# Rotary embedding without the swap matmul, and a last stage that finds x already added: a routed attention kernel

### What does this kernel compute?

```python
xn = layernorm(x)                                   # x: (2, 2048, 256)
q, k, v = split(xn @ w_qkv + b_qkv)                 # 16 heads of 16
q, k = rope(q), rope(k)                             # [t1*cos - t2*sin, t1*sin + t2*cos]
o = softmax(q @ (k / 4).T) @ v
attn = o @ w_out + b_out
idx = argmax(xn @ sign(tile_sigs).T)                # one of 8 per token
ffn = xn @ W[idx] + b[idx]
out = x + attn + ffn
```

### Which lines change?

- The channels of q and k are reordered on the host in the weights: each tensor's first block holds the first halves of all heads, its second block the second halves. The swap matmul goes away: the partner of a channel lies on the same partition in the other block.
- VectorE makes both products from PSUM, adding the bias in the same instruction, into four buffers, and adds or subtracts across the two blocks. The tables of cos and sin are kept for 2048 positions, in two copies with the q and the k scale in them, made by ScalarE group by group.
- v and the routing scores are copied by ScalarE instead of VectorE. The bias of v is not added to v but goes once through the output projection into the output bias row.
- Loads of a head's rows take two runs of 8 rows instead of one of 16.
- x is loaded near slot 29 of the second stage into the tile that the gather writes, GpSimd adds the bias row, and the gather adds on top. The third stage has one VectorE addition a tile, eight PSUM buffers, denominators moved from ScalarE's queue, and waits for the last normalisation by quarters.

```diff
...
-    rope = np.stack([np.tile(np.concatenate([cos, cos]), (heads, 1)),
-                     np.tile(np.concatenate([-sin, sin]), (heads, 1))]).astype(np.float32)
+    rope = np.stack([np.tile(cos, (H, 1)), np.tile(sin, (H, 1))]).astype(np.float32)
...
-            def add_bias(i, s):
-                n, m = i * BODY + s, s % MB
-                act.wait_ge(qk_mm, n + 1)
-                act.wait_ge(swap_mm, n + 1)
-                act.wait_ge(qcos_done, n + 1)
-                nc.scalar.activation(qk_sb[s % 2][:], qk_ps[s % 2][:], ACT.Identity, bias=bqk[:, m:m + 1],
-                                     scale=qk_scale[:, m:m + 1]).then_inc(qk_done, 1)
+            def scale_tables(G):
+                own = slice(G * GROUP, (G + 1) * GROUP)
+                for a in range(2):
+                    for table in (cos_sb, sin_sb):
+                        last = nc.scalar.activation(table[:, a, own], table[:, 1, own], ACT.Copy, scale=qk_scale[:, a * KD:a * KD + 1])
+                last.then_inc(tables_scaled, 1)
...
+            def take_v(i, s):
+                n = i * BODY + s
+                act.wait_ge(v_mm, n + 1)
+                nc.scalar.copy(v_sb[:, bass.ds(n, 1), :].rearrange("p a d -> p (a d)"), v_ps[s % 2][:, 0:D])
+                nc.scalar.copy(gate[:, n, :], v_ps[s % 2][:, D:VN]).then_inc(v_done, 1)
...
-                if exists(i, s - 2):
-                    hi_part(i, s - 2)
+                if exists(i, s - 4):
+                    hi_part(i, s - 4)
...
+                if s % MB == 1 and group(i, s) + 1 < GROUPS:
+                    scale_tables(group(i, s) + 1)
...
-            def cos_product(i, s):
...
-                nc.gpsimd.tensor_tensor(qcos[s % 2][:], qk_sb[s % 2][:], cos_sb[:, bass.ds(G * GROUP, GROUP)],
-                                        ALU.mult).then_inc(qcos_done, 1)
...
+            def products(i, s):
+                n, G, m = i * BODY + s, group(i, s), s % MB
+                if m == 0 and G < GROUPS:
+                    dve.wait_ge(tables_scaled, G + 1)
+                dve.wait_ge(qk_mm, n + 1)
+                if n >= MB:
+                    dve.wait_ge(roped_done, n - MB + 4)
+                own = bass.ds(G % GROUPS * GROUP, GROUP)
+                nc.vector.scalar_tensor_tensor(qcos[m][:], qk_ps[m][:], bqk_raw[:, m:m + 1], cos_sb[:, m // KD, own],
+                                               ALU.add, ALU.mult).then_inc(qcos_done, 1)
+                nc.vector.scalar_tensor_tensor(qsin[m][:], qk_ps[m][:], bqk_raw[:, m:m + 1], sin_sb[:, m // KD, own],
+                                               ALU.add, ALU.mult).then_inc(qsin_done, 1)
+
             def rope_sum(i, s):
...
-                nc.vector.tensor_tensor(qsin[s % 2][:], sw_ps[s % 2][:], sin_sb[:, bass.ds(G * GROUP, GROUP)],
-                                        ALU.mult).then_inc(qsin_done, 1)
...
+                other, sign = (m + 1, ALU.subtract) if m % 2 == 0 else (m - 1, ALU.add)
+                dve.wait_ge(qcos_done, n + 1)
+                dve.wait_ge(qsin_done, n + 1 + (m % 2 == 0))
+                if n >= 2:
                     dve.wait_ge(lo_done, n - 1)
-                nc.vector.tensor_tensor(roped[s % 2][:], qcos[s % 2][:], qsin[s % 2][:], ALU.add).then_inc(roped_done, 1)
+                nc.vector.tensor_tensor(roped[s % 2][:], qcos[m][:], qsin[other][:], sign).then_inc(roped_done, 1)
...
                 if exists(i, s - 1):
-                    take_v(i, s - 1)
-                    rope_sum(i, s - 1)
+                    products(i, s - 1)
+                if exists(i, s - 3):
+                    rope_sum(i, s - 3)
...
-            def swap_halves(i, s):
...
-                nc.tensor.matmul(sw_ps[s % 2][:], swap_sb[:], qk_sb[s % 2][:], start=True, stop=True).then_inc(swap_mm, 1)
...
+                if slot == X_AT:
+                    sp.wait_ge(vh_done, SLOTS)
+                    for g in range(X_PARTS):
+                        sp.dma_start(ffn_sb[:, g * XT:(g + 1) * XT, :], x_tiles[:, g * XT:(g + 1) * XT, :]).then_inc(x_back[g], 16)
...
+            for g in range(X_PARTS):
+                own = ffn_sb[:, g * XT:(g + 1) * XT, :]
+                pool.wait_ge(x_back[g], 16)
+                nc.gpsimd.tensor_tensor(own, own, bout_row[:].unsqueeze(1).broadcast_to([P, XT, D]), ALU.add).then_inc(biased_x, 1)
...
-                nc.gpsimd.indirect_dma_start(ffn_sb[:, n, :], None, y_dram,
-                                             bass.IndirectOffsetOnAxis(row_of[:, n:n + 1], 0)).then_inc(back_in, 16)
+                nc.gpsimd.indirect_dma_start(ffn_sb[:, n, :], None, y_dram, bass.IndirectOffsetOnAxis(row_of[:, n:n + 1], 0),
+                                             compute_op=ALU.add).then_inc(back_in, 16)
...
-    BUFS = 4
...
+    BUFS = 8
...
         def _(pool):
-            for n in range(TILES):
-                if n == TURN:
-                    normalise(pool, nc, LAST // GROUP_HEADS, o_t, rden_t, o_moved, rden_in, normed)
-                pool.wait_ge(x_in[n % TURN], 16 * (n // TURN + 1))
-                nc.gpsimd.tensor_tensor(x_sb[n % TURN][:], x_sb[n % TURN][:], bout_row[:], ALU.add).then_inc(xb_done, 1)
+            normalise(pool, nc, LAST // GROUP_HEADS, o_t, rden_t, o_moved, rden_in, normed)
...
+            for n in range(TILES):
+                if n == 3:
+                    take_rden(dve, nc, LAST, LAST % HEAD_BUFS, den, rden, o_moved, rden_done, rden_out)
                 dve.wait_ge(y_mm, n + 1)
                 if n >= BUFS:
...
+                    dve.wait_ge(y_out[n % BUFS], 16 * (n // BUFS))
+                nc.vector.tensor_tensor(y_sb[n % BUFS][:], y_ps[n % BUFS][:, 0:D], rest_sb[:, n, :], ALU.add).then_inc(y_done, 1)
...
```

More of the change, by code:

```diff
@@ L138, in routed_attention_kernel @@
         ident_h = keep("ident_h", [P, P], F16)
-        stage_a(nc, x, w_qkv, b_qkv, w_out, b_out, sigs_t, bqk_cols, rope, ident, swap, rank, dispatch, token_id,
+        stage_a(nc, x, w_qkv, b_qkv, w_out, b_out, sigs_t, wqk_cols, bqk_cols, bv_cols, rope, ident, rank, dispatch, token_id,
                 units, own_head, parts_dram, fold_dram, xn_dram, v_sb, onehot, ident_sb, ident_h, wout_sb, bout_row, dispatch_sb,
@@ L153, in routed_attention_kernel, with load_stacks, rows @@
         normed = top.enter_context(nc.semaphore("normed"))
-        stage_b(nc, ffn_w, ffn_b, parts_dram, fold_dram, xn_dram, id_dram, y_dram, v_sb, ffn_sb, o_t, rden_t, o_acc, den, rden,
+        stage_b(nc, x, bout_row, ffn_w, ffn_b, parts_dram, fold_dram, xn_dram, id_dram, y_dram, v_sb, ffn_sb, o_t, rden_t, o_acc, den, rden,
                 o_moved, rden_done, rden_out, rden_in, normed, rden_dram, onehot, ident_sb, ident_h,
                 dispatch_sb, id_sb, q_st, k_st, f_st, stack_in, vh, shift, ones, before, chunk_max, exp_scale)
-        stage_c(nc, x, out, o_t, rden_t, o_acc, den, rden, o_moved, rden_done, rden_out, rden_in, normed, rden_dram,
-                ffn_sb, wout_sb, bout_row)
+        stage_c(nc, out, o_t, rden_t, o_acc, den, rden, o_moved, rden_done, rden_out, rden_in, normed, rden_dram,
+                ffn_sb, wout_sb)
 def folded(qt):
     return qt % 4 != 0
-def load_stacks(sp, parts_dram, fold_dram, q_st, k_st, f_st, signal, row, b):
+def load_stacks(sp, parts_dram, fold_dram, q_st, k_st, f_st, signal, h, b):
+    def rows(dram, a, which, h, cols):
+        return dram[a, which * D:(which + 1) * D].rearrange("(e h d) n -> e h d n", e=2, h=H)[:, h, :, cols]
     for first in (0, HALF):
@@ L170, in load_stacks @@
             to = slice(first + r * DH, first + (r + 1) * DH)
-            sp.dma_start(q_st[to, :], parts_dram[qa, bass.ds(row, DH), b * L:(b + 1) * L]).then_inc(signal, 16)
-            sp.dma_start(k_st[to, :], parts_dram[ka, bass.ds(row + D, DH), b * L:(b + 1) * L]).then_inc(signal, 16)
+            own = slice(b * L, (b + 1) * L)
+            sp.dma_start(q_st[to, :], rows(parts_dram, qa, 0, h, own)).then_inc(signal, 16)
+            sp.dma_start(k_st[to, :], rows(parts_dram, ka, 1, h, own)).then_inc(signal, 16)
             if first == 0:
-                sp.dma_start(f_st[to, :], fold_dram[ka, bass.ds(row, DH), b]).then_inc(signal, 16)
+                sp.dma_start(f_st[to, :], rows(fold_dram[:, :, b], ka, 0, h, slice(0, 2 * QCOLS))).then_inc(signal, 16)
 def take_rden(dve, nc, slot, u, den, rden, o_moved, rden_done, rden_out):
@@ L192, in move_o, with move_den @@
         sp.dma_start(o_t[first:first + DH, g, c * 512:(c + 1) * 512], o_acc[a][VW * c:VW * c + DH, :]).then_inc(o_moved[a], 16)
-        sp.dma_start(den[a][VW * c:VW * (c + 1), :],
+def move_den(engine, slot, o_acc, den, o_moved):
+    a = slot % 2
+    for c in range(QC):
+        engine.dma_start(den[a][VW * c:VW * (c + 1), :],
                      o_acc[a][VW * c + DH:VW * c + DH + 1, :].rearrange("a (p n) -> a p n", p=VW)).then_inc(o_moved[a], 16)
@@ L217, in normalise, with stage_a @@
     for c in range(QC):
[L218 to L223, removed]
```

(165 more changed lines are left out.)

87 lines of the change are left out of this document (24 added, 63 removed).

### Where does the old version spend its time?

How to read it: one execution, slowest core, us unless ns; L and a number is a source line. 1 busy time by engine, 2 the same in 40 slices (tenths; PEclk the granted TensorE clock), 3 DMA queues, 4 the chain that set the end, 5 groups by cost and what they waited for, 6 DMA issues and landing times. The chain is left out here.

```text
span 1551.4 us, 39552 instructions
## 1 busy us (share of the span) xinstructions
PE 1452.7 (94%) x13111; PEld 472.1 (30%) x13111; DVE 1254.9 (81%) x2719; ACT 1270.4 (82%) x1574; POOL 359.3 (23%) x457
## 2 busy tenths in 40 slices
PE   6997999999999899989999899989998999999997
PEld 3553222222222222222222222222222222233225
DVE  5777899798888788878888788878887888888607
ACT  4653179899999899989999799979998999999980
POOL 5986036100110031100110031001100211000707
PEclk9998589899999999999999999989999999999998
DMA  6544201311322122211322132223211123110416
GB/s 219 177 131 153 53 2 38 77 46 46 66 66 49 45 55 55 61 29 52 66 62 50 44 66 66 49 51 65 62 47 33 44 61 62 35 38 17 115 27 208
DMA packets 83528, 104.17 MB, mean 67 GB/s; under 512 B 31301, under 2 KB 65749, under 8 KB 82530
## 3 DMA queue, kind: packets, MB, share of 16 engines
q1 hardware_dynamic: 67104, 66.89, 16.8%
q0 software_dynamic: 10512, 29.44, 7.6%
q10 hardware_dynamic: 5682, 4.95, 1.2%
HBM read 71.93 MB, written 24.42 MB: 62 GB/s over the span
## 5 line engine op out<-in xcount | busy, mean ns | idle before, releaser
L1179 ACT ACTIVATE probs<-st_ps 128x1024 f32<-128x1024 f32 x1024 | 1018.4, 1038 | 29.6 <-PE st_ps L1403 13.4
L1206 DVE TENSOR_REDUCE chunk_max<-wide_ps 128x1 f32<-128x512 f32 x1276 | 847.6, 686 | 182.3 <-PE wide_ps L1389 171.9
L1418 PE MATMUL o_ps<-probs,vh 128*32 128x256 f32 x8192 | 664.7, 397 | 34.8 <-issue 18.2
L1403 PE MATMUL st_ps<-q_st,k_st 51*128 51x512 f16 x2048 | 643.4, 388 | 0.0
L1389 PE MATMUL wide_ps<-k_st,q_st 48*128 48x512 f16 x1276 | 468.3, 396 | 8.2 <-DVE chunk_max L1206 2.3
L1145 ACT ACTIVATE apart_abs<-wide_ps 128x512 f32<-128x512 f32 x384 | 232.7, 606 | 132.8 <-PE wide_ps L1389 108.4
L1389 PE MATMUL wide_ps<-f_st,q_st 48*128 48x512 f16 x768 | 304.7, 398 | 8.8 <-DVE chunk_max L1206 7.0
L1418 PEld LDWEIGHTS o_ps<-probs,vh 128*32 128x32 f32 x8192 | 162.3, 108 | 393.2 <-issue 331.4
L1212 DVE CUSTOM_DVE_ANT_0 fold_sum<-wide_ps,apart_abs 128x512 bf16<-128x512 f32 x384 | 261.6, 681 | 5.5 <-PE wide_ps L1389 3.2
L1389 PEld LDWEIGHTS wide_ps<-k_st,q_st 48*128 48x128 f16 x1276 | 115.6, 93 | 323.5 <-issue 201.3
L1087 POOL COPY vh<-v_sb 128x256 f32<-128x256 f32 x32 | 12.5, 396 | 807.7 <-ACT o_acc L1165 804.4
(11 more groups left out here) (141 smaller groups left out, 762.5 us busy)
## 6 DMA issues: line engine op xcount, KB each, us to landing
q_st<-qk_parts SPq DMA_DIRECT2D x192, 64.0 KB, 2.6
k_st<-qk_parts SPq DMA_DIRECT2D x192, 64.0 KB, 2.6
qk_parts<-parts SPq DMA_DIRECT2D x16, 512.0 KB, 3.0
ffn_sorted<-y_tile SPq DMA_DIRECT2D x40, 128.0 KB, 2.0
xn<-xn_sb SPq DMA_DIRECT2D x8, 512.0 KB, 4.0
o_t<-o_acc SPq DMA_DIRECT2D x128, 32.0 KB
rden_t<-rden SPq DMA_DIRECT2D x32, 128.0 KB, 2.6
out_dram<-y_sb SPq DMA_DIRECT2D x32, 128.0 KB, 2.7
```

The costliest lines, as they stand in the source:

```text
L1179: nc.scalar.activation(probs[kt % P_BUFS][:, half * (L // 2):(half + 1) * (L // 2)], st_ps[half][:], ACT.Exp, scale=scale).then_inc(exp_do ...
L1206: nc.vector.tensor_reduce(maxima[:, qt, j:j + 1], wide_ps[k % WIDE][:], AX_X, ALU.max).then_inc(wide_read, 1)
L1403: mm = nc.tensor.matmul(st_ps[half][:, c * 512:(c + 1) * 512].rearrange("p (c q) -> p c q", c=2), k_st[u][HALF:HALF + RA, kt * P:(kt + 1) ...
L1418: last = nc.tensor.matmul(o_ps[VW * c:VW * (c + 1), half * OQ:(half + 1) * OQ], vh[u][:, kt, :], probs[kt % P_BUFS][:, q:q + OQ], start=(k ...
```

### What were the times without the change?

| | before |
|---|---|
| median of 3 runs | 1547.37 us (1546.26 to 1548.03) |
| profiled execution, own time | 1553.24 us |
| profiled execution, span | 1551.4 us |
| busy over the span: TensorE / VectorE / ScalarE / GpSimd | 94% / 81% / 82% / 23% |
| busy from 40 to 60 us, of 20: TensorE / VectorE / ScalarE / GpSimd | 19.52 / 15.19 / 11.91 / 19.92 |
| busy from 80 to 100 us, of 20: the same | 20.00 / 14.77 / 11.35 / 15.23 |
| busy from 1515 to 1552 us, of 37: the same | 25.06 / 25.22 / 0.00 / 27.04 |
| granted TensorE clock from 40 to 135, 150 to 165, 1515 to 1552 us | 1.00, 0.50, 0.85 of 2.4 GHz |

### What happened to the run time?

The kernel now needs 0.91% more time.

The changed kernel took 1560.26 us (1559.40 to 1561.27) against 1546.82 us for the kernel before in the same runs: a ratio of 1.0091, 95% interval 1.0071 to 1.0111. It is 13.4 us slower, and it lies 34 us above the forecast of 1526 us. The profiled executions differ by less, with spans of 1559.3 and 1551.4 us, because the profiled execution of before (1553.24 us) was itself some 6 us above its median; the places of the differences are read from the spans, their total from the medians. So 5.5 of the 13.4 us have no place in the two traces; the mean granted TensorE clock was 0.960 in the profiled execution of before and 0.963 to 0.968 in eighteen later ones. Of nineteen later executions of the kernel before, whose median of 1546.31 us is the reference of the experiments, one took 2137.83 us at a mean granted clock of 0.555 and counts in no ratio.

The account below looks back on a forecast made before the run. TensorE paced the projection loop, with VectorE the next limit after the change, and TensorE was to bind the last stage. Gains of 11 us in front and 10 at the end took 1547.4 to 1526 us, range 1515 to 1538.

Parts of the forecast that it names:

- TensorE's pace without the swap: Projection loop: without the swap TensorE needs 2.6 us a block plus about 0.25 for transposes; could give back 27 us.
- VectorE as the next limit: Projection loop: VectorE's products, sum and statistics take about 3.1 us a block against 3.7 before, saving about 18 us.
- the front part: Projection loop and what precedes it: after stalls (6 us) and table scaling (about 3 us), gains 9 or more, taken as 11.
- The longer drain: End of the projection loop: the longer drain costs nothing beyond noise.
- Last stage bound by TensorE: Last stage: 32 tiles at 0.88 us each from 1509.0 end at 1537.2, span 1541 against 1551.4, gaining 10 us.
- x's load and addition beside the slots: Attention slots: they stay as they are; x's load and addition fit beside them.
- The strongest way to be slower: Projection loop: GpSimd holds VectorE's three passes to 1.33 us, 4.6 us a block, about 1569 us; slower overall had chance 0.04.
- the terms in front: First stage: the savings less stalls and table scaling, giving 9 us or somewhat more, taken as 11.

Follow-up runs that it names:

- the three variants with the early x: The changed kernel with row loads by channel (1544.16 us), with the store of normalised rows issued earlier (1549.02 us), and with both edits (1528.39 us).

### Why was the prediction wrong?

**The main cause.** The change was forecast to save 21 us, to 1526 us: 11 in the first stage and 10 in the last, with the attention slots between them as they were. It cost 13.4. The step that failed is what the sum put at nothing: what the new layout does to the transfers. The larger part are the loads of a head's rows, which had no term. With the channels reordered, a head's 16 rows are two runs of 8, and the access pattern's outermost count is 2 instead of 16. While those loads ran alone the DMA share was 0.13, that of two engines of 16, at 50 GB/s; before it had been 0.42 at 117 GB/s. Put alone into the kernel before, these loads made it 19.6 us slower (1565.91 against 1546.31 us). With only the order of the pattern changed, so that 8 is outermost, the changed kernel fell from 1560.26 to 1544.16 us.

This is the rule that the Trainium skill states in "DMA: Bandwidth & Descriptors", section "Why a DMA increments its semaphore by 16 and not by 1": a transfer is spread over the largest number of engines, up to 16, that divides the slowest dimension of both its sides. By that rule the new loads get two engines, and the trace agrees, with a share of 0.12 to 0.14 in the windows in which such loads run alone. That the reordered pattern gets eight is the rule's. The run does not tell: its share was 0.28 at 82 GB/s, and fifteen loads issued 0.70 us apart come to 85 GB/s (an estimate from the issue times and 864 KB), so the issue alone would hold it there.

The loss did not come in the loads themselves but in what stood behind them. At the end of the first stage, two stores took 6.32 us to issue where they had taken 1.57, and the second stage started 15.6 us after the last low part (the smaller of the two float16 parts, GpSimd's last work on q and k) instead of 4.2. In slot 1 (the second of the 32 heads), SyncE went on 12.8 us after its write of 8 KB of reciprocals instead of 6.1, and TensorE waited 12.1 us for the rows after them instead of 2.3. In the other slots the same order of transfers found enough slack: from slot 3 to slot 28 the changed kernel lost nothing.

**TensorE's pace without the swap (2.6 us a block): right.** Projections came every 2.61 us within a group.

**VectorE as the next limit (3.1 us a block): right as a price, wrong as the limit.** Its three passes took 742, 740 and 937 ns, 2.4 us where 2.5 was forecast. But within a group the projections kept TensorE's pace. The loop won 0.8 us, where 11 were forecast for the front part, because I had not looked at the order of SyncE's queue. High and low parts now come two steps later, SyncE waits for them, and only then stores the next group's normalised rows; ScalarE waits for that store before it overwrites the buffer, 15.5 us in all, with v, parts and the next input behind it. From the first projection of one group to that of the next it took 17.3 to 19.5 us in the three groups with these stalls, 14.9 in the first group and 13.1 to 13.8 in the others. With the store issued one group earlier the last projection started at 120.21 instead of 133.48, and the time fell by 11.2 us. A group of 13.1 us is 3.3 us a block, close to the forecast's 3.1, but by luck: in such a group TensorE was busy for 11.57 of 13 us and waited 1.51 for ScalarE's copy of the transposed input, while VectorE was busy for 10.43.

**The longer drain, put at nothing: wrong by 2.1 us.** From the start of the last projection to the end of the last low part it took 12.2 us instead of 10.1, the same with both repairs.

**Last stage bound by TensorE, 10 us gained: right, slightly small.** From the last head's output copy to the end it took 31.4 us instead of 43.3, 11.9 less; 32 tiles took 27.88 us, 0.87 each, where 0.88 was forecast. The granted clock stood at 1.00 through these tiles; before, it had stood at 0.50 from 1523 to 1534 us, and how much of the 11.9 that was is open.

**x's load and addition beside the slots, free: wrong by about 3 us.** Slot 29, in which 4 MB of x arrive, took 43.6 us instead of 40.6; in the three variants with the early x it took 42.8 to 44.4, and 40.5 in the kernel before with split loads. The trace shows where: GpSimd adds the bias row to x for 18.14 us there, and a small VectorE operation (128x16, float16 out), 0.16 us in most slots, took 2.25 us and ended 0.03 us after GpSimd's last addition. In the three variants it took 2.68, 2.42 and 2.22 us and ended 0.03 to 0.04 us after it as well. TensorE waited 2.20 us for VectorE, and in the changed kernel its granted clock then stood at 0.50 from 1444 to 1448 us. So it is the addition, by these times, and not the transfer; SyncE's write of the reciprocals came 26.5 us into the slot, as before. Neither the addition nor the transfer was taken out by itself.

**The strongest way to be slower** that I named, VectorE's passes stretched by GpSimd to 1.33 us each, did not happen: the mean of the sum fell from 1164 to 937 ns. The direction that came true was not among what I had weighed, at a chance of 0.04 for slower.

With both repairs (the loads in the other order, the store issued earlier) the kernel took 1528.39 us, 17.9 less than before and 2.4 above the forecast. That it comes so near is in part luck, as misses cancel: the second stage started 8.5 us earlier where 11 were forecast (the terms in front had given 9 and were rounded up without a reason), the last stage gained 11.9 instead of 10, and slot 29 lost 3.1 instead of nothing, 17.3 in sum. What stays open: the second stage still starts 7.6 us after the last low part there, 4.2 in the kernel before, and whether loads on all 16 engines would close that was not tried; and 5.5 of the 13.4 us have no place in the pair of traces.

### What carries over to other kernels?

When a change reorders a layout, follow every transfer that reads it and look at the outermost count of its pattern: from 16 to 2, with the same bytes, cost 19.6 us of 1546 here, for the most part in waits of other transfers. When a stage gets quicker or its outputs come later, read the in-order queues (SyncE's stores, ScalarE's work) as a schedule: a store that had slack behind a slower loop becomes the limit, and issuing it one group earlier was worth 11 us. A DMA share that stands still at a small fraction, 0.12 to 0.14 here in the windows of the loads, can be a count of engines and not a low load. And before work is given to an idle GpSimd, look at what VectorE does beside it: 18 us of additions cost slot 29 about 3 us.

### What did the runs show of the hardware?

- A 64 KB load of 16 rows took SyncE 0.42 us to issue as one run of rows, 0.59 us as 2 x 8 and 0.66 us as 8 x 2.
- 8 KB of reciprocals, written behind fifteen such 2 x 8 loads, held SyncE for 12.8 us, while the mean DMA share of that time (0.13) looked idle; at the same place it was 6.1 us with loads of one run, and 2.3 us with loads of 8 x 2. That the write waits for the two engines with the backlog is inferred.
- A VectorE operation of 128x16 with float16 output took 2.2 to 2.7 us instead of 0.16 when it started beside GpSimd's additions of 128x2048 float32, and in all four kernels ended within 0.04 us of the last of them.
- TensorE's granted clock stood at 0.50, the lower of its two levels (1.2 of 2.4 GHz), in the first part of the second stage of every kernel here, after a stretch in which TensorE had been mostly idle (1.01 to 2.14 us busy in each 5 us from 135 to 155 in the changed kernel). It was back at 1.00 by 205 us with both repairs, and still at 0.50 until 220 us in the changed kernel, where the stage began 21 us later. From the stage's first matmul to the output copy of slot 0 it took 96.4 to 98.0 us in all six kernels, so the longer pause in front cost its own length and no further time at the lower clock.
